# Products of zeros on TensorE in the waits of the feed-forward and state-space steps

### What is the reference?

```python
x = x + attention(layernorm(x))      # gated linear attention, x is 16 x 1024 x 256
x = x + ffn(layernorm(x))
x = x + state_space(layernorm(x))    # convolution of 4 taps, projection, scan over 1024 steps
x = x + ffn(layernorm(x))

def fp4_linear(x, w):                # both sides rounded to a grid by blocks of 16
    return einsum('bsk,nk->bsn', fp4_quant_dequant(x), fp4_quant_dequant(w))

def ffn(x, w_gate, w_up, w_down):    # 256 -> 704 -> 256
    h = silu(fp4_linear(x, w_gate)) * fp4_linear(x, w_up)
    return fp4_linear(h, w_down)
```

### What was edited?

A tensor of zeros is set once by GpSimd, ahead of the loop. At five places in TensorE's step, each just ahead of a wait, a table gives for some turns x a number of products of zeros (128 x 32 by 128 x 256, f16). They are written to partitions 96 to 127 of bank 3, where the state-space projection uses partitions 0 to 79 only. The tables hold 250 products: 20 ahead of parts, 151 ahead of f_xT, 19 ahead of the state-space transpose, 37 and 23 ahead of the two waits for f_hT. The attention gets none; since the attention used bank 3, turn 1 also waits for its last y.

```diff
+def idle_products(nc, zeros, out, count):
+    for _ in range(count):
+        nc.tensor.matmul(out, zeros[:, 0:out.shape[0]], zeros[:], start=True, stop=True)
...
     def gpsimd(pool):
+        nc.gpsimd.memset(zeros[:], 0.0).then_inc(zeros_ready, 1)
...
             if k == 0:
+                pe.wait_ge(zeros_ready, 1)
                 pe.wait_ge(ident_in, 16)
...
+    idle_ps = banks[3 * QUADRANT:, 3, 0:2 * P]
...
+    PARTS_IDLE = {3: 8, 18: 12}
+    GATE_IDLE = {1: 18, 2: 7, 10: 6, 12: 12, 13: 9, 14: 10, 19: 4, 20: 34, 21: 26, 22: 4, 24: 9, 25: 12}
+    NORM_IDLE = {16: 12, 17: 5, 18: 2}
+    FIRST_H_IDLE = {16: 3, 17: 3, 18: 10, 35: 7, 36: 7, 37: 7}
+    LAST_H_IDLE = {16: 5, 17: 5, 18: 3, 35: 3, 36: 4, 37: 3}
...
+            idle_products(nc, zeros, idle_ps, PARTS_IDLE.get(x, 0))
             if slot_live(x):
                 pe.wait_ge(parts_ready, slots_through(x))
...
+                if x == 1:
+                    pe.wait_ge(before.y_ready, before.groups)
+                idle_products(nc, zeros, idle_ps, GATE_IDLE.get(x, 0))
                 pe.wait_ge(xT_ready, through(x))
...
             else:
+                idle_products(nc, zeros, idle_ps, NORM_IDLE.get(x, 0))
                 state_space_transpose(k)
             if live(h):
+                idle_products(nc, zeros, idle_ps, FIRST_H_IDLE.get(x, 0))
                 pe.wait_ge(hT_ready, 2 * through(h) - 1)
                 transpose_h(h, HT_FIRST, HC)
...
             if live(h):
+                idle_products(nc, zeros, idle_ps, LAST_H_IDLE.get(x, 0))
                 pe.wait_ge(hT_ready, 2 * through(h))
```

More of the change, by code:

```diff
@@ L312, in low_on_vector, with gated_attention @@
                                                 ALU.mult, ALU.subtract).then_inc(self.low_ready, 1)
-def gated_attention(nc, ctx, banks, ident, level_masks, load_ident, load_masks, load_state_space, later_loads, quantizer_of, x_in, x_res, Wq, bq, Wk, bk, Wv, bv, Wg, bg, Wo, bo, gamma, beta):
+def idle_products(nc, zeros, out, count):
+    for _ in range(count):
+        nc.tensor.matmul(out, zeros[:, 0:out.shape[0]], zeros[:], start=True, stop=True)
+def gated_attention(nc, ctx, banks, zeros, ident, level_masks, load_ident, load_masks, load_state_space, later_loads, quantizer_of, x_in, x_res, Wq, bq, Wk, bk, Wv, bv, Wg, bg, Wo, bo, gamma, beta):
     batches, seq, D = x_in.shape
@@ L374, in gated_attention @@
     update_ps = y_ps[:, 1, :]
+    idle_keys_ps, idle_update_ps = keys_ps[:, 0:2 * P], update_ps[:, 0:2 * P]
+    zeros_ready = sem("zeros_ready")
     ident_in, masks_in, weights_in, biases_in, bo_in, beta_in, output_in, later_in = (
@@ L956, in load, with feed_forwards_and_state_space @@
         sp.dma_start(self.w_out[N:N + 1], b_out.rearrange("(o d) -> o d", o=1)).then_inc(loaded, 16)
-def feed_forwards_and_state_space(nc, ctx, banks, before, ident, ident16, x_res, gateT, upT, downT, downT_low, units, floors, ssm, seq, out_view):
+def feed_forwards_and_state_space(nc, ctx, banks, zeros, before, ident, ident16, x_res, gateT, upT, downT, downT_low, units, floors, ssm, seq, out_view):
     tiles, D = x_res.shape[1], x_res.shape[2]
@@ L1649, in hybrid_block @@
         ident16 = ctx.enter_context(nc.sbuf_tensor("ident16", [P, P], F16))
+        zeros = ctx.enter_context(nc.sbuf_tensor("zeros", [P, 2 * P], F16))
         gateT = ctx.enter_context(nc.sbuf_tensor("gateT", [P, 2, D // P, inter], F16))
@@ L1679, in hybrid_block @@
         attention = gated_attention(
-            nc, ctx, banks, ident, level_masks, load_ident, load_masks, load_state_space, 16 * ssm.loads, quantizer_of, x, x_res,
+            nc, ctx, banks, zeros, ident, level_masks, load_ident, load_masks, load_state_space, 16 * ssm.loads, quantizer_of, x, x_res,
             *(inputs["L0_attn_a_" + w] for w in ("Wq", "bq", "Wk", "bk", "Wv", "bv", "Wg", "bg", "Wo", "bo", "gamma", "beta")))
-        layers = feed_forwards_and_state_space(nc, ctx, banks, attention, ident, ident16, x_res, *parts, ssm, seq, out_view)
+        layers = feed_forwards_and_state_space(nc, ctx, banks, zeros, attention, ident, ident16, x_res, *parts, ssm, seq, out_view)
         (first, last), (fill, drain) = attention.span, layers.span
```

### Where does the old version spend its time?

How to read it: one execution, slowest core, us unless ns; L and a number is a source line. 1 busy time by engine, 2 the same in 40 slices (tenths; PEclk the granted TensorE clock), 3 DMA queues, 4 the chain that set the end, 5 groups by cost and what they waited for, 6 DMA issues and landing times. The chain is left out here.

```text
span 459.8 us, 8771 instructions; the slowest of 8 cores (449.9 to 459.8 us)
## 1 busy us (share of the span) xinstructions
PE 359.9 (78%) x3089; PEld 235.6 (51%) x3089; DVE 363.3 (79%) x721; ACT 277.1 (60%) x602; POOL 199.2 (43%) x282
## 2 busy tenths in 40 slices
PE   1766787887567679999888797685687799999965
PEld 1442654646454346666545464352355566666643
DVE  1489679898769788999987978874799799999861
ACT  2312235453466768888797449757769766865531
POOL 2340426444245656776574325432136334563220
PEclk9957789999655989999989798788899999999997
DMA  6770000000000000000000000000000000000000
GB/s 112 171 210 2 0 3 1 4 1 1 2 0 0 2 1 1 2 1 1 2 1 1 0 2 0 2 0 0 2 0 8 18 23 3 25 23 24 24 24 24
DMA packets 9614, 8.31 MB, mean 18 GB/s; under 512 B 1873, under 2 KB 9314, under 8 KB 9570
## 3 DMA queue, kind: packets, MB, share of 16 engines
q1 hardware_dynamic: 9570, 7.74, 6.8%
HBM read 5.64 MB, written 2.10 MB: 17 GB/s over the span
## 5 line engine op out<-in xcount | busy, mean ns | idle before, releaser
L1226 PE MATMUL banks<-gateT,f_xT 128*128 128x192 f16 (+1 forms) x384 | 75.6, 348 | 31.4 <-ACT f_xT L1327 31.4
L1164 POOL TENSOR_TENSOR f_t<-f_t,f_inverse 128x960 f32<-128x960 f32 (+2 forms) x38 | 60.5, 1593 | 85.9 <-DVE f_inverse L1586 85.7
L1226 PE MATMUL banks<-upT,f_xT 128*128 128x512 f16 (+1 forms) x384 | 68.5, 319 | 0.0
L1226 PEld LDWEIGHTS banks<-gateT,f_xT 128*128 128x128 f16 x384 | 36.5, 106 | 62.4 <-ACT f_xT L1327 37.0
L1556 DVE SCALAR_TENSOR_TENSOR f_total<-f_magic,f_t 128x960 f32<-128x960 f32 (+2 forms) x38 | 39.3, 1034 | 24.9 <-ACT f_magic L1337 24.8
L1226 PEld LDWEIGHTS banks<-upT,f_xT 128*128 128x128 f16 x384 | 34.2, 101 | 17.1
L1529 DVE TENSOR_REDUCE f_scale<-f_t 128x60 f32<-128x960 f32 (+2 forms) x38 | 37.6, 990 | 4.0 <-ACT f_t L1368 1.5
L1571 DVE SCALAR_TENSOR_TENSOR f_on_grid<-f_magic,f_total 128x960 f16<-128x960 f32 (+2 forms) x38 | 37.9, 998 | 0.6
L1521 DVE SCALAR_TENSOR_TENSOR f_t<-banks,units,f_silu 128x704 f32<-128x704 f32 x32 | 28.1, 878 | 10.8 <-ACT f_silu L1356 10.7
L1327 ACT ACTIVATE f_xT<-banks 128x512 f16<-128x512 f16 x32 | 18.9, 589 | 27.0 <-PE banks L1220 27.0
L1337 ACT ACTIVATE f_magic<-f_t 128x960 f32<-128x960 f32 (+2 forms) x38 | 33.2, 873 | 3.0 <-POOL f_t L1164 2.7
(11 more groups left out here) (191 smaller groups left out, 870.5 us busy)
## 6 DMA issues: line engine op xcount, KB each, us to landing
x_res<-L_attn_a_x SPq DMA_DIRECT2D x4, 512.0 KB, 10.5
out<-x_res SPq DMA_DIRECT2D x8, 256.0 KB, 2.2
w_rows<-L_ffn_w_down SPq DMA_DIRECT2D x1, 704.0 KB, 13.0
w_rows<-L_ffn_w_gate SPq DMA_DIRECT2D x1, 640.0 KB, 10.7
w_rows<-L_ffn_w_up SPq DMA_DIRECT2D x1, 640.0 KB, 11.5
w_qkg<-L_attn_a_Wq SPq DMA_DIRECT2D x1, 128.0 KB, 4.1
w_qkg<-L_attn_a_Wk SPq DMA_DIRECT2D x1, 128.0 KB, 4.6
w_qkg<-L_attn_a_Wg SPq DMA_DIRECT2D x1, 128.0 KB, 4.8
```

Of the source, the lines that this page charges most:

```text
L1164: nc.gpsimd.tensor_tensor(t, t, broadcast(inverse[:, blocks].unsqueeze(2), [P, count, QBLOCK]), ALU.mult).then_inc(t_ready, 1)
L1226: last = nc.tensor.matmul(out[:, first:end], xT[:, n % 2, c], w[:, side, wc, first:end], start=j == 0, stop=j == len(passes) - 1)
```

### What were the times without the change?

| | before |
|---|---|
| time, median of 3 runs | 461.35 us |
| the profiled execution: its time | 461.72 us |
| its span on the slowest core | 459.8 us |
| spans of the 8 cores | 449.9 to 459.8 us |
| TensorE matmul busy, share of the span | 359.9 us, 78% |
| VectorE busy | 363.3 us, 79% |
| ScalarE busy | 277.1 us, 60% |
| GpSimd busy | 199.2 us, 43% |

### What did the forecast say?

The prediction took a chain through TensorE and back, waiting for ScalarE's f_xT, with low clock after some waits, as the bound. Sum: 461.35 - 12 (low clock regained) + 3 (overruns, stretches staying low) = 452 us, range 443 to 460.

### Did it help?

New time over old: 0.9735, so faster.

The changed kernel takes 451.36 us, the median of 4 runs, against 460.74 us of the kernel before in 4 runs beside it. The ratio of the times is 0.9735, with a 95% interval of 0.9697 to 0.9773, so it is faster by 2.3 to 3.0%. (The ratio leaves out runs in which one die had a lower granted clock than the other, two of the four here; by it the gain is 12.2 us, by the medians 9.4 us.)

The account below looks back on a forecast made before the run.

Parts of the forecast that it names:

- TensorE's wait for f_xT and its return bound the loop: In the loop, TensorE's gate and up products wait for ScalarE's f_xT, 31.4 us in 32 waits, longest 5.5 us.
- 27 us of added products fit into idle time: On TensorE, 250 added products at 0.11 us each make 27 us, nearly all inside idle time.
- About 18 us of low-clock excess on the slowest core: From 160 us to the end, some eight low-clock stretches of 2 to 3 us excess each, about 18 us in all.
- 12 us of time if all of it went: Were all 18 us of excess gone, 0.04 of mean clock would return, worth some 12 us of kernel time.
- The rate behind the 12 us: Between two cores, 0.921 against 0.896 of granted clock goes with 452.0 against 459.8 us: 7.8 us for 0.025.
- the forecast's 36 us of low clock: Time at low clock that would go if all 18 us of excess after the first tiles went.
- 3 us off for overruns and low stretches that stay: Taken off the 12 us gain for stretches that stay low and products that overrun their wait.
- The 12 products ahead of the last tiles of the first pass: At the end of the first pass, these products of zeros overrun their wait by about half a microsecond.
- The strongest way to the other side: In filled waits the clock stays low, products take 0.21 us, overruns reach some 10 us: 471 us; slower by over 2% 0.05.

### Why was the prediction right, and where a step of it failed?

The main cause of the measured outcome is the granted clock behind the waits. With products of 256 columns in the waits the mean over the cores rose from 0.910 to 0.946 and the feed-forward and state-space part fell from 311.9 to 301.7 us on the mean core; the same 250 products with 16 columns each left that part at 310.4 us and the time within its uncertainty of the kernel before (ratio 0.994, 0.986 to 1.002). The forecast was 452 us, and 451.36 us was measured, inside 443 to 460. That the two lie so close is luck. The 451.36 us are the median of 448.18, 448.45, 454.26 and 458.35 us, and by the ratio of the times the gain is 12.2 us where 9.4 us was forecast, so the sum came out 3 us short.

- TensorE's wait for f_xT and its return bound the loop, and the clock after the wait is its price. This held. On the slowest core six gate products behind the waits of 1.88 and 5.47 us fell from 2.74 to 1.47 us once the waits were filled. The Trainium skill, "TensorE: Matmul & The Clock Gate", section "Why this matters for your kernels", counsels against longer idle gaps between bursts of matmuls in mid-kernel. For the wait of 5.47 us the traces agree, with six gate products at 2.74 against 1.47 us; but the clock also fell around a wait of 1.68 us and held through one of 3.15 us, so here the length of one gap did not decide it.
- 27 us of added products fit into idle time. This held: their busy time on the page is 33.1 us, somewhat more than the 27 us, and still the wait for f_xT shrank by 18.3 us, and on the mean core no stretch of the loop became longer. The reverse was measured too: with the same products just behind the waits the loop takes 26.9 us more than with them inside, and 16.7 us more than with none. That the first figure equals the 27 us is chance, as the clock lost again is in it.
- About 18 us of low-clock excess on the slowest core, and 12 us of time if all of it went. Both were counted too low for that core. From 160 us on it was at the lower clock for 44 us, which is 22 us of excess; after the change the slowest core has 3 us of low clock left from turn 0 on, and that part takes 13.4 us less (the granted clock of the part went from 0.92 to 0.99). On the mean core the clock rose by 0.036 and the gain was 10.0 us. The rate behind the 12 us, two cores that differ by 7.8 us for 0.025 of clock, came near the measured one by luck: 4.2 of the 7.8 us arise ahead of turn 0, at 141.2 and 145.4 us, where the change adds nothing. In the loop the same two cores differ by 14 us of low clock and 3.7 us of time, 0.26 us for each, and by that the forecast's 36 us of low clock would have been worth 9 us (an estimate). The change itself gave 0.30 us for each us of low clock removed, 10.2 us for 33.6 us on the mean core.
- 3 us off for overruns and low stretches that stay. This is the step that failed: by the ratio the whole gain was 12.2 us, and nothing came off the 12. Of its two reasons one did not occur. The 12 products ahead of the last tiles of the first pass were to overrun their wait by half a microsecond, judged by the wait of the trace before, 0.62 us (on the slowest core). After the change they took 1.48 us and 0.31 us of wait was left behind them: the savings ahead had let TensorE come sooner, while VectorE's parts came when they did. A wait read from the old trace grows when what is ahead of it shrinks. That same effect made the loss that was really there on the slowest core, at turn 22: the wait for the parts grew from 0.74 to 2.40 us, has no products, and the gate products behind it ran 1.2 us longer than at full speed. The other reason, stretches that stay low, was real on every core, one or two of them each; but at 0.30 us for each us of low clock the 3 us of it that the slowest core kept are worth 1 us (an estimate), not 3.
- Not foreseen: the cores drew together, 9.9 us from the fastest to the slowest before and 3.4 us after. The slowest core gained 13.4 us where the mean one gained 10.0 us, and the time is that of the slowest. The cores that had lost most to the low clock, 49 us of it against 35 to 38 us, had most to win.
- The strongest way to the other side, zeros at 0.21 us each and overruns of 10 us, didn't come about with the products in the waits. At turn 20 they took 3.89 us, 0.11 us each; the longest of the loop's waits had 1.65 us to spare. In small it did happen at turn 14 of five cores: ten zeros took 2.0 to 2.3 us there, 0.2 us each, and left nothing of the wait, and the six gate products behind took 2.1 to 2.35 us.

What stays open: how much of each local gain reaches the time of the slowest core. With products in turns 0 to 15, in 16 to 21 and in 22 to 37 alone, the part from turn 0 to the end gained 4.4, 3.8 and 2.2 us on 2, 4 and 6 cores, together what all gave at once (10.2 us). The whole times gained only 0.7, 0.2 and 0.5%, against 2.65%. A moved low stretch at turn 22 and cores at a granted clock of 0.81 bear on it; the intervals of those three kernels, half a per cent to each side, leave the rest undecided.

### What carries over to other kernels?

When the granted clock falls behind waits that can't be shortened, work inside the wait buys the clock back, but it has to fill most of the wait with columns: 16-column products brought nothing that could be told, and at a wait of 5.5 us half-filling brought nothing either, while at the waits of 1.1 us and less at the end of the program half was enough on seven of eight cores. Put the filler ahead of the wait and let it end before the awaited data come; behind the wait the same filler made the loop 16.7 us longer in place of 10.2 us shorter. After each saving read the waits again, as they move downstream and want filling there, and weigh the gain on the slowest core, which here had more low stretches than most.

### What did the runs show of the hardware?

Which wait costs the clock can't be told from its own length. Before the change, core 1 lost the clock at turn 13 after a wait of 1.68 us (timeline of TensorE, core 1; 1.47 us is full speed):

```profile
242.16 2.51 PE L1226 MATMUL banks<-gateT,f_xT 128*128 128x512 f16 x6 [1.68 <-ACT f_xT L1327]
```

Core 7 ran the same products at full speed after 1.66 us, and at turn 1 it kept full speed through 3.15 us (the same view, core 7; 1.96 us for twelve is full speed):

```profile
154.68 1.96 PE L1226 MATMUL banks<-gateT,f_xT 128*128 128x512 f16 x12 [3.15 <-ACT f_xT L1327]
```

Products of zeros, writing only 32 partitions, count for the clock: neither their data nor their small weight (128 x 32) kept them from holding it. After 3.89 us of them the next gate products ran at full speed. With 16 columns each, the same 34 products left 4.53 us of that wait idle, and the gate products took 2.74 us.

A third level showed up besides 1.2 and 2.4 GHz. In the run with products in turns 0 to 15 alone, core 0 had 30 us at 0.81, and 12 gate products took 2.34 us there against 1.96 us:

```profile
150.00:180.00 30.00, 28.73 (x188) 17.36 (x187) 27.32 (x52) 21.33 (x53) 18.56 (x29) 0.81 0.01 2
```

The Trainium skill, "TensorE: Matmul & The Clock Gate", section "Part 1: The HAM clock gate (the "warmup" mystery)", tells of a limiter that takes a whole die to 13/16 of the clock once three of its cores run dense matmuls. The level agrees, 0.81; that three busy cores bring it on no run here isolates. Of the whole die this execution does not show it: cores 0 to 3 and 6 and 7 had the level, while cores 4 and 5 stood at 1.00 from 150 to 180 us of their own time; whether all cores passed that stretch at the same moment the trace does not tell.
